# First pair's scores, sigma and four factors computed in the tail of the first stage; Vs^T splits, etr and constants rearranged in it

**Profiler page.** The page is one execution under the profiler, slowest core; times in us unless marked ns, Lnnn a source line. Parts: engine busy times, 40 slices in busy tenths (PEclk is TensorE's granted clock), DMA queues, the critical chain, the costliest instruction groups (busy, mean ns, idle before and its releaser), DMA issues. The chain is left out here.

```text
span 2978.4 us, 62195 instructions
## 1 busy us (share of the span) xinstructions
PE 2808.6 (94%) x21448; PEld 1920.8 (64%) x21448; DVE 2069.5 (69%) x3348; ACT 1489.6 (50%) x2064; POOL 1805.7 (61%) x1548
## 2 busy tenths in 40 slices
PE   6889996999999999999999999999999999968999
PEld 4656663666676666666677667666676667745665
DVE  4776774777776776777677777767776777769662
ACT  3654563555555555555555545545555555523221
POOL 2322322677677766777677767767676777744553
PEclk9986897999999999999999999999999999979999
DMA  4443445545455554545455554545455454453331
GB/s 159 164 149 129 156 175 179 175 142 178 153 162 162 152 173 135 176 141 178 135 176 164 153 169 140 174 132 182 144 178 160 147 173 142 126 152 98 112 98 54
DMA packets 571757, 450.20 MB, mean 151 GB/s; under 512 B 25046, under 2 KB 514646, under 8 KB 571422
## 3 DMA queue, kind: packets, MB, share of 16 engines
q1 hardware_dynamic: 569102, 437.20, 47.6%
q0 software_dynamic: 2320, 8.76, 0.8%
HBM read 376.67 MB, written 69.21 MB: 150 GB/s over the span
## 5 line engine op out<-in xcount | busy, mean ns | idle before, releaser
L1301 PE MATMUL p_l<-vt_split,sig 128*128 128x512 f16 x5376 | 1224.7, 382 | 20.3 <-issue 12.0
L1301 PEld LDWEIGHTS p_l<-vt_split,sig 128*128 128x128 f16 x5376 | 519.2, 98 | 591.8 <-issue 32.7
L990 POOL TENSOR_TENSOR sig<-z,sig 128x512 f16<-128x512 f32 x384 | 561.5, 1483 | 552.7 <-ACT sig L1188 537.1
L1323 PE MATMUL p_d<-y_split,p_split 128*128 128x192 f16 x9216 | 794.5, 246 | 8.0 <-DVE p_split L1065 8.0
L1323 PEld LDWEIGHTS p_d<-y_split,p_split 128*128 128x128 f16 x9216 | 765.8, 98 | 25.1 <-DVE p_split L1065 8.9
L1061 DVE SCALAR_TENSOR_TENSOR p_k<-cheb_tile,fac,p_c 128x1024 f32<-128x1024 f32 x384 | 479.0, 1275 | 321.7 <-PE p_c L1310 319.4
L1065 DVE TENSOR_TENSOR p_split<-p_k,p_split 128x1024 f16<-128x1024 f32 x384 | 564.0, 1469 | 4.6 <-ACT p_split L1198 3.4
L1198 ACT ACTIVATE p_split<-p_k 128x1024 f16<-128x1024 f32 x384 | 403.6, 1053 | 267.2 <-DVE p_k L1061 258.6
L1176 ACT ACTIVATE z<-z 128x1024 f32<-128x1024 f32 x128 | 134.3, 1050 | 377.3 <-DVE z L1052 377.3
L726 PE MATMUL p_y<-kx,xt 96*128 96x288 f16 x1536 | 238.2, 316 | 37.0 <-DVE yt L423 33.1
L1188 ACT ACTIVATE sig<-z 128x512 f16<-128x512 f32 x384 | 219.8, 619 | 101.6 <-POOL z L1001 94.8
(11 more groups left out here) (218 smaller groups left out, 3256.5 us busy)
## 6 DMA issues: line engine op xcount, KB each, us to landing
cheb_tile<-in_cheb SPq DMA_DIRECT2D x384, 512.0 KB, 4.8
bs_tile<-in_bs SPq DMA_DIRECT2D x128, 512.0 KB, 3.9
y_scratch<-yt SPq DMA_DIRECT2D x128, 288.0 KB, 2.1
y_split<-y_scratch SPq DMA_DIRECT2D x128, 288.0 KB, 5.1
xf<-in_x SPq DMA_DIRECT2D x16, 768.0 KB, 6.1
cheb_rows<-in_cheb SPq DMA_DIRECT2D x24, 512.0 KB, 4.5
x_res<-in_x SPq DMA_DIRECT2D x128, 96.0 KB, 2.1
x_scratch<-hold SPq DMA_DIRECT2D x128, 96.0 KB, 2.0
```

The source lines that it names most:

```text
L990: nc.gpsimd.tensor_tensor(sig[:, par, f, 1], src, sig[:, par, f, 0], ALU.subtract).then_inc(s_lo, 1)
L1301: last = nc.tensor.matmul(p_l[:, bank], sig[:, par, f, w, t * P:(t + 1) * P], vt[:, v, x, t], start=(start and t == 0 and w == 0 and x == ...
L1323: last = nc.tensor.matmul(p_d[:, j % 2, 0:C], pkx[:, w, k, t], yx[:, bp, t, m, k * C:(k + 1) * C], start=(t == 0 and k == 0 and w == 0 and ...
```

**Old kernel.**

| | kernel before |
|---|---|
| median of 3 runs | 2983.54 us |
| profiled execution: time, span of the core | 2980.22 us, 2978.4 us |
| TensorE busy over the span | 94% |
| VectorE, ScalarE, GpSimd busy | 69%, 50%, 61% |
| mean granted TensorE clock | 0.966 |
| granted clock in slices of 30 us, from 120 us on | 1.00, 0.77, 0.77, 0.72, 0.61, 0.78, 0.63, 1.00, 1.00, 1.00, 1.00, 0.87, 0.61, 0.94, 1.00 |
| first stage ends, middle stage's first instruction | about 480 us, 481 us |

**Computes.**

```python
# x: (16, 1024, 12, 16); B, N, T, F, K = 16, 1024, 12, 16, 3
xp = transpose(layernorm_over_nodes(x), (0, 1, 3, 2))
prod_t = einsum('btn,bnu->btu', einsum('bnft,n->btf', xp, U1) @ U2, einsum('f,bnft->bnt', U3, xp))
E = softmax(einsum('tu,buv->btv', Ve, sigmoid(prod_t + be)), axis=1)
x_tat = einsum('bnft,btu->bnfu', xp, E)
lhs_s = einsum('bnft,t->bnf', x_tat, W1) @ W2
rhs_s = einsum('f,bnft->btn', W3, x_tat)
S = softmax(einsum('nm,bmv->bnv', Vs, sigmoid(einsum('bnt,btm->bnm', lhs_s, rhs_s) + bs)), axis=1)
rhs_c = einsum('kij,bij,bift->kbjft', cheb, S, x_tat)
x = x + transpose(relu(einsum('kbjft,kfo->bjot', rhs_c, Theta)), (0, 1, 3, 2))
t = tokens(x)                                   # 12*16 tokens of 1024 in each batch
x = untokens(t + base_linear(ln(t)) + top2_gated_lora(ln(t)))
```

**Modification.**

- Start: TensorE begins with x and two of the constants loaded, not all of them; the sums of `ua` over the nodes come after the first transposes; ScalarE executes one dummy Tanh at its start.
- Every step: `etr` (E repeated over the features) is made by one ScalarE activation straight from `eex`, and no longer by two VectorE instructions through `et`; the second half's `ua` products are split in two around the transposes.
- Vs^T: the greatest values are found two rows in each of steps 1 to 4 and no longer all in step 1; the splits move from steps 3 to 11 to steps 6 to 14, with one part after each of several y blocks and no longer all in one place; the block combinations move from GpSimd to VectorE. The steps of the batches are no longer partly a hardware loop.
- End of the first stage: `lr` and `bs_tile` of the first pair are loaded in the last steps, and scores, sigma and four of seven factors of that pair are computed among the last step's y blocks; `sig` lies where Vs^T was staged. The middle stage begins with the remaining three factors. Three of the greatest values that stood in the tail move one step ahead.

```diff
...
 def v_now(i):
 
 
-    if not isinstance(i, int) or i < 3 or i > 2 * VT + 3:
+    if not isinstance(i, int) or i < V0 or i > V0 + 2 * VT:
         return []
-    t, u = divmod(i - 3, 2)
+    t, u = divmod(i - V0, 2)
...
         for k in range(K):
             load_cheb(k, 1)
 
+        def first_pair():
+
+            for i in range(2):
+                sp.dma_start(bst[:, i], a["bs"][i]).then_inc(s_bs[i], 16)
+            sp.wait_ge(s["lrst"], 32)
+            sp.wait_ge(s_lrpad, 1)
+            sp.dma_start(lr[0:48, :, :], lr_d[0]).then_inc(s_lr, 16)
...
 
         x_low(0, 0)
         x_low(1, 1)
-        pool.wait_ge(s["aB"], 1)
-        nc.gpsimd.partition_all_reduce(am_all[:, VS:VS + 1], amax[:, VS:VS + 1], P, ABSMAX).then_inc(s["allB"], 1)
-        def v_combine(i):
-            t, u = divmod(i - 3, 2)
-            if u == 0:
-                if t:
-                    pool.wait_ge(s["vl"], 7 * t - 1)
-                    nc.gpsimd.tensor_tensor(v_part(t - 1, V_T4), v_part(t - 1, V_B21), v_part(t - 1, V_T2),
-                                            ALU.subtract).then_inc(s["vc"], 1)
-                if t < VT:
-                    pool.wait_ge(s["vmax"], NT)
-                    wait(pool, s["vc"], 4 * t)
-                    nc.gpsimd.tensor_tensor(v_part(t, V_T3), v_part(t, V_B22), v_part(t, V_T1),
-                                            ALU.subtract).then_inc(s["vc"], 1)
-            elif t < VT:
-                pool.wait_ge(s["vc"], 4 * t + 1)
-                nc.gpsimd.tensor_tensor(v_part(t, V_T1), v_part(t, V_T1), v_part(t, V_B11),
-                                        ALU.subtract).then_inc(s["vc"], 1)
-                pool.wait_ge(s["vc"], 4 * t + 2)
-                nc.gpsimd.tensor_tensor(v_part(t, V_T2), v_part(t, V_B22), v_part(t, V_T1),
-                                        ALU.subtract).then_inc(s["vc"], 1)
+
+        def all_reduce_vs():
+            pool.wait_ge(s["aB"], 1)
+            nc.gpsimd.partition_all_reduce(am_all[:, VS:VS + 1], amax[:, VS:VS + 1], P, ABSMAX).then_inc(s["allB"], 1)
 
...
+        x_low(B - 1, 1)
+
+        def low(f, src):
+            pool.wait_ge(s_hi, f + 1)
+            nc.gpsimd.tensor_tensor(sig[:, 0, f, 1], src, sig[:, 0, f, 0], ALU.subtract).then_inc(s_lo, 1)
+
+        low(A_11, z[:, 0, 0])
+        low(A_12, z[:, 0, 1])
+        pool.wait_ge(s_sig, 2)
+        nc.gpsimd.tensor_tensor(zs[:, :], z[:, 1, 0], z[:, 1, 1], ALU.add).then_inc(s_comb, 1)
+        pool.wait_ge(s_comb, 1)
+        nc.gpsimd.tensor_tensor(z[:, 1, 0], z[:, 0, 0], z[:, 1, 0], ALU.subtract).then_inc(s_comb, 1)
+        pool.wait_ge(s_comb, 2)
+        pool.wait_ge(s_lo, 1)
+        nc.gpsimd.tensor_tensor(z[:, 0, 0], zs[:, :], z[:, 0, 0], ALU.subtract).then_inc(s_comb, 1)
+        pool.wait_ge(s_comb, 3)
+        pool.wait_ge(s_lo, 2)
+        nc.gpsimd.tensor_tensor(z[:, 0, 1], z[:, 0, 1], z[:, 0, 0], ALU.subtract).then_inc(s_comb, 1)
+        low(A_S2, z[:, 0, 0])
+        low(A_S1, zs[:, :])
         pool.wait_ge(s["aC"], 4)
         nc.gpsimd.partition_all_reduce(am_all[:, CHEB:9], amax[:, CHEB:9], P, ABSMAX).then_inc(s["allC"], 1)
...
+        def v_combine(i, n):
+
+            t, u = divmod(i - V0, 2)
+            if i < V0 or i > V0 + 2 * VT:
+                return
+            if u == 0 and n == 0 and t:
+                dve.wait_ge(s["vl"], 7 * t - 1)
+                nc.vector.tensor_tensor(v_part(t - 1, V_T4), v_part(t - 1, V_B21), v_part(t - 1, V_T2),
+                                        ALU.subtract).then_inc(s["vc"], 1)
+            if u == 0 and n == 1 and t < VT:
+                dve.wait_ge(s["vmax"], NT)
+                wait(dve, s["vc"], 4 * t)
+                wait(dve, s["vl"], 7 * t - 1)
+                nc.vector.tensor_tensor(v_part(t, V_T3), v_part(t, V_B22), v_part(t, V_T1),
+                                        ALU.subtract).then_inc(s["vc"], 1)
+            if u == 1 and n == 0:
+                dve.wait_ge(s["vc"], 4 * t + 1)
+                nc.vector.tensor_tensor(v_part(t, V_T1), v_part(t, V_T1), v_part(t, V_B11),
+                                        ALU.subtract).then_inc(s["vc"], 1)
+            if u == 1 and n == 1:
+                dve.wait_ge(s["vc"], 4 * t + 2)
+                nc.vector.tensor_tensor(v_part(t, V_T2), v_part(t, V_B22), v_part(t, V_T1),
+                                        ALU.subtract).then_inc(s["vc"], 1)
...
+        def add_bs(i, h):
+            dve.wait_ge(s_bs[i], 16)
+            dve.wait_ge(s_prod, 2 * i + h + 1)
+            nc.vector.scalar_tensor_tensor(z[:, i, h], p_s[:, :], fac[:, 0:1],
+                                           bst[:, i, 4 * h:4 * h + 4, :].rearrange("p t v -> p (t v)"),
+                                           ALU.mult, ALU.add).then_inc(s_z, 1)
...
                 meanwhile()
             if i is None:
 
+                add_bs(0, 1)
                 lr_low(p, 0)
+                add_bs(1, 0)
                 y_low(p, 0)
                 lr_low(p, 1)
+                add_bs(1, 1)
                 y_low(p, 1)
-                w_max(0)
-                cheb_max(0, 0)
+                cheb_max(2, 0)
                 y_low(p, 2)
                 y_low(p, 3)
...
+                dve.wait_ge(s["chmax"], K * NT)
+                nc.vector.tensor_reduce(amax[:, CHEB:CHEB + 1], chmax[:, :, :], AX.XY, ALU.max).then_inc(s["aC"], 1)
...
-            def split_then_y():
-                for t, f in v_now(i):
+            def split(n):
+                for t, f in v_now(i)[n:n + 1]:
                     v_low(t, f)
-                y_low(p, 0)
-
+                if isinstance(i, int) and i == B - 1:
+                    if n == 1:
+                        w_max(0)
+                        dve.wait_ge(s["wmax"], 8)
+                        nc.vector.tensor_reduce(amax[:, WB:WB + 1], wmax[:, :], AX.X, ALU.max).then_inc(s["aC"], 1)
+                    elif n == 3:
+                        cheb_max(0, 0)
...
+            def greatest(t):
+                if isinstance(i, int) and 1 <= i <= NT // 2:
+                    vs_max(2 * i - 2 + t)
+
+            if isinstance(i, int) and (i + 1 - V0) % 2:
+                v_combine(i + 1, 0)
...
-                         NEWTON * i, 1e-6, 7, split_then_y)
+                         NEWTON * i, 1e-6, 7, lambda: y_low(p, 0))
...
+            if first:
+                dve.wait_ge(s["uas"], 1)
+                nc.vector.tensor_scalar(uas[:, :], p_e[0:HC, 0:18], float(N), None, ALU.mult).then_inc(s["uasc"], 1)
+                dve.wait_ge(s["uasc"], 1)
...
-            if second:
-                vs_max(0, 4)
...
+            greatest(0)
+            split(0)
...
+            greatest(1)
+            split(1)
+            split(2)
...
-            dve.wait_ge(s["erc"], i + 1)
-            nc.vector.tensor_scalar(et[:, :], eex[:, :], erc[:, 0:1], None, ALU.mult).then_inc(s["et"], 1)
-            dve.wait_ge(s["et"], i + 1)
-            wait(dve, s["erep"], i)
-            nc.vector.tensor_copy(etr[:, :, :, :].rearrange("p h t f -> p (h t) f"),
-                                  et[:, :].unsqueeze(2).broadcast_to([T, T, F])).then_inc(s["etr"], 1)
...
+        def tanh(i):
+            act.wait_ge(s_z, 2 * i + 2)
+            nc.scalar.activation(z[:, i], z[:, i], ACT.Tanh, scale=0.5).then_inc(s_tanh, 1)
+
+        def scale(i):
+            act.wait_ge(s_tanh, i + 1)
+            nc.scalar.activation(z[:, i], z[:, i], ACT.Copy, scale=SIG_UP / 2, bias=SIG_UP / 2).then_inc(s_sig, 1)
+
+        def factor(f, src):
+            if f == A_11:
+                act.wait_ge(s["vl"], 7 * VT)
+            if f == A_S1:
+                act.wait_ge(s_comb, 1)
+            elif f == A_S2:
+                act.wait_ge(s_comb, 3)
+            else:
+                act.wait_ge(s_sig, 1)
+            nc.scalar.activation(sig[:, 0, f, 0], src, ACT.Copy).then_inc(s_hi, 1)
+
...
             if i is None:
                 kl_high(p, 1 - par)
                 kx_high(p, 1 - par)
                 lr_high(p, 0)
+                tanh(0)
                 y_high(p, 0)
+                scale(0)
                 lr_high(p, 1)
-                for t in range(1, NT):
+                factor(A_11, z[:, 0, 0])
+                y_high(p, 1)
+                factor(A_12, z[:, 0, 1])
+                tanh(1)
+                y_high(p, 2)
+                scale(1)
+                for t in range(3, NT):
                     y_high(p, t)
+                factor(A_S2, z[:, 0, 0])
+                factor(A_S1, zs[:, :])
                 return
             wait(act, s["xtl"], 2 * i - 1)
             x_copy(i, 0)
...
-            for t, f in v_now(i):
-                act.wait_ge(s["pB"], 6)
-                if f >= V_T1:
-                    act.wait_ge(s["vc"], 4 * t + (4 if f == V_T4 else 3))
-                nc.scalar.activation(vt[:, f, 0, t, :], v_part(t, f), ACT.Copy, scale=fac[:, 4:5]).then_inc(s["vh"], 1)
+            def split(n):
```

(171 more changed lines are left out.)

65 lines of the change are left out of this document (25 added, 40 removed).

**Outcome.** The edit saved 3.0% of the run time.

| | before | changed |
|---|---|---|
| median | 2987.06 us (4 runs, 2962.24 to 2998.61) | 2893.16 us (4 runs, 2890.56 to 2897.09) |
| ratio, 95% interval | 1 | 0.9698 [0.9634, 0.9761] |
| profiled execution: time, span | 2980.22 us, 2978.4 us | 2890.56 us, 2888.7 us |
| mean granted TensorE clock | 0.966 | 0.986 |

The changed kernel is 3.0% faster, about 94 us by the medians and 89.7 us by the two profiled spans. Single runs of the kernel before scatter between 2950 and 3019 us, and the ratios with their intervals leave out those that fell in a slow state (over 1.5% above the fastest beside it), so a ratio and two medians can give different gains.

A forecast was written before the change was run, and what follows sets the result against it. First-stage steps were held by a chain of small results through all engines, TensorE close behind and itself the limit at the lowered clock. 6 + 11 + 12 + 20 = 49 us off, so 2935 us; range 2905 to 2968 us.

The forecast's parts named there:

- The clock: First stage, Vs^T splits: TensorE itself is the limit at the lowered clock; of some 50 us lost, 20 counted back.
- The combinations on VectorE: Vs^T in the first stage: the combinations add about 0.7 us each to a fuller VectorE.
- etr on ScalarE: Every first-stage step: the 1.15 us copy to etr leaves VectorE; net 0.7 us in 16 steps, 11 us.
- Start: TensorE's first product on x awaits only x and two constants, activation table loaded ahead: 6 us off.
- Handover: First stage to middle stage: with four factors ready, TensorE can multiply from about 484 us, not 501.18: 12 us off.
- a clock that stays up: Case for the whole kernel: if the clock stays full throughout, the time is near 2905 us.

**Why the prediction was wrong.**

Main cause of the measured outcome: the splits of Vs^T no longer stand in one lump in front of a y block (12 matmuls) that TensorE waits for, and its clock stays near 2.4 GHz. Of 89.7 us in the profiled spans, 51.5 us come from the nine steps in which Vs^T is split (29.7 us each before, 24.0 now). In them TensorE was busy 236.8 us at a granted clock of 0.81 before, and 194.8 us at 0.98 after, with the same work. Spreading the splits, alone, in the kernel before shortened those nine steps by 40.6 us, 37.5 of them busy time of TensorE, and put the kernel at 0.9880 [0.9785, 0.9975] of its time; putting them in one place again in the changed kernel lengthened them by 31.4 us, 25.0 of them busy time. That it is the clock was shown by leaving every instruction where it was before and filling TensorE's pause with 14 useless matmuls a step: about 30 us more work, and the nine steps took 242.0 us, not 267.2, at a clock of 0.96.

Point by point:

- **The clock (the step that failed).** The prediction saw that TensorE at a low clock was the limit there, put the loss at some 50 us, and then counted 20 us back, "since I can't tell that spreading keeps the clock up". The 20 us were too small: the nine steps gave 51.5 us, and spreading the splits, without anything else, 40.6 us. The trace of the kernel before pointed that way: the clock was 1.00 until 160 us, TensorE paused there for 1.90 us behind four splits on VectorE, and from 165 us on the clock was 0.50. The low stretches lay in steps 5 to 10, all of which hold splits, and from step 12 on, without splits, the clock was 1.00 until 450 us. It did not settle it: steps 3, 4 and 11, with splits, ran at full clock (25.1, 25.3 and 23.8 us), step 3 with a pause of 2.05 us. Which pause is followed by the low clock stays open. The Trainium skill's page "TensorE: Matmul & The Clock Gate", section "HAM oscillation — how this bites in real kernels", tells of a kernel in which a wait for a transfer between groups of matmuls brought the slow clock back every time. The traces here agree in kind, with shorter waits, for VectorE, and not every time: a y block took 3.06 us after such a pause where the clock fell, and 1.64 us where it did not.
- **The combinations on VectorE (wrong in sign, in the changed kernel).** The combinations are the sums and differences of blocks of Vs^T that the change moved from GpSimd to VectorE. The forecast put them as a cost, for a fuller VectorE. Put back on GpSimd in the changed kernel, they made it 15.1 us slower. VectorE's product `kf` took up to 1.82 us beside them instead of 0.75, on the chain, and the clock over the nine steps was 0.91, not 0.98. The Trainium skill's page "GPSIMD Engine Reference", section "1. Specifications", says that GpSimd shares its SBUF interfaces with VectorE and that VectorE instructions with two SBUF inputs meet contention; the trace agrees, `kf` having two such inputs.
- **etr on ScalarE (right in kind, too large).** Forecast: `etr`, which was a VectorE copy ahead of a y block, saves 0.7 us in each of 16 steps, 11 us. With it back on VectorE the changed kernel lost 6.2 us: 0.95 us in each of steps 2 to 5, about 0.1 us in each step with splits. The copy then took 0.29 us in 11 of 16 steps, and not the 1.15 us that the forecast reckoned with: those came from a GpSimd instruction running beside it.
- **Start (too small).** Forecast: awaiting fewer constants and loading the activation table early saves 6 us; measured 9.6 us to the first reciprocal `erc`. TensorE's first product on x began 7.5 us earlier, and the table load of 1.28 us, which had stood behind TensorE's first transposes, now ran at 0.75 us beside the loads. No run took the start alone.
- **Handover (right).** Forecast: with four factors of the first pair ready, the middle stage's products begin earlier, 12 us. Measured 11.4 us: the dense products begin 37.1 us after the last `erc`, not 50.2, and twelve more of them are left, which costs 1.6 us. No run took this part alone, and TensorE still stands idle for 11.36 us before these products.
- **Not in the sum.** Steps 1 and 2 gave 8.8 us: before, step 1 held eight searches for greatest values of Vs^T on VectorE and took 32.35 us, 10.1 of them idle on TensorE, at a clock of 0.88; now it takes 26.36 us at 1.00. No run was made on that part alone. The middle stage gave 6.4 us, of which two cycles gave 4.5. In one of them TensorE paused 2.39 us before its products and the clock fell, where the changed kernel paused 2.12 us and it did not; timelines and windows of both kernels, before first:

```profile
1437.20 9.63 PE L1301 MATMUL p_l<-vt_split,sig 128*128 128x512 f16 x36 [2.39 <-issue]
...
1440.00:1445.00 5.00, 5.00 (x21) 2.06 (x20) 1.41 (x3) 2.49 (x3) 3.21 (x6) 0.82 0.63 175
```

```profile
1351.45 7.94 PE L1411 MATMUL p_l<-vt_split,sig 128*128 128x512 f16 x36 [2.12 <-issue]
...
1355.00:1360.00 5.00, 5.00 (x28) 2.39 (x27) 2.75 (x4) 1.82 (x2) 3.88 (x6) 1.00 0.80 231
```

  In the experiments the middle stage took 2118.8 and 2118.9 us with the old code and 2112.4, 2112.9 and 2115.7 us with the new; why those pauses differ stays open.

The terms so came out as 9.6 (start) + 8.8 (steps 1 and 2) + 51.5 (nine steps) + 3.5 (four other steps) + 11.4 (handover) + 6.4 (middle stage) - 1.4 (rest) = 89.8 us, the 89.7 us of the spans but for rounding, against 6 + 11 + 12 + 20 = 49 us. The forecast of 2905 us for a clock that stays up was above the 2893.16 us measured: the start gave more, and steps 1 and 2 and the middle stage were not counted as gains.

**What to carry to other kernels.**

Where the granted clock dips, look in windows of a few us for what TensorE did just before, and break up the wait rather than the work: the same instructions, placed between the blocks instead of four in a row, were worth some 40 us, although TensorE's idle time as a whole fell by only 3 us. Do not judge by the length of one pause: 2.05 us was harmless in one step and 1.90 us was not in another. A quick test is to put useless matmuls into the pause; if the kernel gets faster, it is the clock. And before a side job is given to a less busy GpSimd, look at what VectorE does at that moment, since both can get slower.

**What the runs showed of the hardware that was not expected.**

- A VectorE copy of 12x192 elements took 0.29 us when a GpSimd instruction began almost with it (0.07 us ahead) and 1.15 us when one of 1.19 us had begun 0.14 us ahead, ending as that one ended. A VectorE product of 96x576 elements, `kf`, went from 0.75 to 1.82 us beside a GpSimd subtraction of 128x512, which took 1.88 us itself, where others of its kind took 1.27.
- Pauses of TensorE of 1.0 to 2.05 us at the same place of a step were followed by the low clock in some steps and not in others; what decides it stays open.
- The last cross-partition reduction of the first stage on GpSimd came 5.87 us after the instruction before it, though its input had been there for over 13 us; an earlier one in the same kernel came 5.95 us after the instruction before it. In the kernel before, where GpSimd had stood idle for 23.66 us, the last one ran within 0.2 us of its input. The rows, changed kernel first:

```profile
412.79 0.40 POOL L396 PARTITION_ALL_REDUCE am_all<-amax  x1 [5.87 <-issue]
```

```profile
479.12 0.40 POOL L368 PARTITION_ALL_REDUCE am_all<-amax  x1 [23.66 <-DVE amax L603]
```

  The Trainium skill's page "GPSIMD Engine Reference", section "2.1 Instruction dispatch", says that the first call to a freshly loaded kernel of GpSimd pays about 6 us more, for loading its code; this gap agrees in size. It now stands in the handover: GpSimd makes factors until 406.9 us, the reduction ends at 413.2, and TensorE, idle since 403.4, goes on at 414.7; what the gap costs was not tried.
